# A depthwise 7x7 convolution re-tiled from four row blocks of 32 to six column phases of 21 rows

## The chip, the cores and the metric

One core of one Trainium2 chip runs the whole kernel in one launch. The metric is device time in microseconds (us) of that core, from the first to the last instruction and a little around it. Each of three runs gives one time; a profiled execution gives the trace that the rows below are read from. TensorE multiplies matrices, VectorE and ScalarE work element by element, GpSimd does small setup work and issues some transfers, SyncE only issues transfers. All transfers run on 16 DMA engines that the issuing queues share.

## What is computed

x has the shape (16, 224, 224, 32): sample, row, column, channel. Four layers follow each other, each `x = x + layer(group_norm(x))`, group_norm over 16 groups of two channels. The third layer is the one that the change is about, a depthwise convolution of 7 x 7 with bias, relu and a factor:

```python
def _L2_conv_ref(x, W, b):
    SIGMA = 1.5
    y = lax.conv_general_dilated(x, W, window_strides=(1, 1), padding='SAME', feature_group_count=C, ...)
    return jax.nn.relu(y + b) * SIGMA ** 2
...
x = x + _L0_conv_ref(_gn(x), ...)    # box sums at four scales, logarithms, slope
x = x + _L1_conv_ref(_gn(x), ...)    # cosine transform and FFT, 32 x 32 modes mixed, plus x @ W.T + b, relu
x = x + _L2_conv_ref(_gn(x), W, b)   # the 7 x 7 convolution
x = x + _L3_conv_ref(_gn(x), ...)    # cosine transform and FFT, 64 x 64 modes mixed
```

## The kernel before

Six stages run one after the other: pass_fractal (layer 0), mix_modes for 32 x 32 modes, pass_spectral (layer 1, the rest), pass_conv (layer 2, and the forward transform of layer 3), mix_modes for 64 x 64 modes, pass_inverse (layer 3, the rest). Between them data goes through DRAM: tmp_x holds x2 (out of pass_spectral) and x3 (out of pass_conv).

**Phases.** Columns are kept by phase: column y = NP * q + ph with NP = 4 phases and NY = 56 values of q. x2 lies in DRAM as (sample, row, phase, channel, q), x3 as (sample, row, channel group, phase, four channels, q). There are 8 channel groups (cg) of CG = 4 channels.

**pass_conv, loads.** Image rows are cut into NB = 9 blocks of RB = 26 rows; each block needs 3 rows more above and below, 32 in all. In SBUF the partitions are 4 phases x 32 rows, and the free dimension holds block, channel, q. `load(e, cg)` on SyncE issues one DMA for each phase (L1228): 32 partitions, for each of them 9 pieces of 4 * 56 * 4 = 896 bytes. `store(e, cg)` (L1234) issues one for each phase: 26 partitions with 9 pieces of 896 bytes. Both are issued when the group's four channels are added up (x3_ready): first the loads of group cg + 4 (X2 has four buffers), then the stores of cg (X3 has two buffers, freed by x3out).

**pass_conv, a channel.** VectorE normalises channel c + 2 into N2 (three instructions at L1417: the first block, the last, and the seven between, which differ in the coefficients of rows outside the image). N2 has a zero column on both sides. TensorE's `conv` (L1279) multiplies a 128 x 128 band matrix, which holds the column of weights for all phases, with N2 shifted by s = 0, 1, 2: three matmuls of 9 * 56 = 504 columns into one PSUM bank, c % 2. ScalarE applies relu with factor 2.25 and bias into Rl (L1384, relu_ready), and VectorE adds Rl and X2 into X3 (L1460, x3_ready). TensorE waits for relu_ready of channel c - 2 before it writes a bank again; ScalarE waits for x3_ready of c - 2.

**pass_conv, the previous sample.** In the same loop the previous sample's x3 is read back and transformed: ScalarE issues `reload` (L1337: two DMAs of 112 partitions, pieces of 3584 bytes), copies it to column order (`by_channel`, L1344), TensorE multiplies over rows (`over_rows`, L1289: 32 instructions of 128 columns for a group, PSUM banks 2 to 5, two buffers), ScalarE evicts that (`keep_rows_done`, L1352), and at the end of the sample come `over_columns` (L1301) and `keep_modes`. This happens once in three channels: by_channel at c % 3 == 1, reload, over_rows and VectorE's `statistics` at c % 3 == 2, the eviction at c % 3 == 0. Each engine takes its instructions in this order.

**Around it.** pass_spectral writes x2: VectorE adds a unit of 16 columns into XO, eight instructions of 128 elements (L1137), takes group statistics of the previous sample (L1104, 32 instructions a sample in units 0 to 7), and SyncE stores 2 * NP pieces, one a unit. pass_inverse reads x3 (X3 loads of SyncE), TensorE multiplies 2 * 224 columns (L1544), VectorE adds (L1590), GpSimd issues the output.

## Time and profile before

| | us |
|---|---|
| median of three runs | 7545.31 |
| lowest run | 7542.49 |
| highest run | 24241.59 |
| profiled run | 7550.94 |
| its span, first to last instruction | 7549.4 |

| engine | busy us | share of the span | instructions |
|---|---|---|---|
| TensorE matmul | 6634.7 | 88% | 36704 |
| VectorE | 5403.9 | 72% | 10761 |
| ScalarE | 4031.2 | 53% | 6054 |
| GpSimd | 326.8 | 4% | 274 |

PE is TensorE's matmuls and PEld its weight loads, DVE VectorE, ACT ScalarE, POOL GpSimd, SP SyncE; a q behind an engine's name is its queue, where transfers are issued. Names begin with the stage's letter: a_ for pass_fractal, b_ for mix_modes, c_ for pass_spectral, d_ for pass_conv, e_ for pass_inverse. Idle time of an engine that is not the bound costs nothing.

### The profile page before, as it was taken

The numbers are of one execution on the slowest core, as the hardware profiler recorded it, in microseconds if no ns is written. First come the engines' busy times: TensorE is split into PE (matmuls) and PEld (weight loads), VectorE is DVE, ScalarE is ACT, GpSimd is POOL, SyncE is SP. The second block draws the span as 40 slices with busy tenths as digits, with TensorE's granted clock in tenths as the row PEclk, the third lists the DMA queues.
The fourth block names the chain that finished last, engine by engine and source line by source line (L and its number), as shares of the span: only waits on it lengthen the run. The fifth ranks groups of instructions, "written<-read, shape, count | busy, mean of one in ns | idle before, by whom it ended". The sixth has DMA issues, their size and how long they took to land. (4 is left out here: it accounts for less than half of the span.)

```text
span 7549.4 us, 110163 instructions
## 1 busy us (share of the span) xinstructions
PE 6634.7 (88%) x36704; PEld 4279.4 (57%) x36704; DVE 5403.9 (72%) x10761; ACT 4031.2 (53%) x6054; POOL 326.8 (4%) x274
## 2 busy tenths in 40 slices
PE   5999999999999999589999979999999999635998
PEld 2555555555555555467777736666666666523444
DVE  8999999999999998547667755555555555266666
ACT  4998889898989899522222214343444434101221
POOL 0000000000000000010000000000000000000111
PEclk9999999999999999889999989999999999667999
DMA  2222222222222221466666677676767666399999
GB/s 84 75 75 75 75 75 75 75 75 75 75 75 75 75 75 36 154 186 215 195 194 215 214 198 178 165 183 163 181 163 185 169 174 161 115 326 274 359 358 336
DMA packets 664672, 1176.91 MB, mean 156 GB/s; under 512 B 201842, under 2 KB 511586, under 8 KB 651202
## 3 DMA queue, kind: packets, MB, share of 16 engines
q1 hardware_dynamic: 597442, 916.81, 39.5%
q10 hardware_dynamic: 47104, 140.54, 6.8%
q0 software_dynamic: 19712, 114.31, 3.8%
q8 instruction: 228, 3.74, 0.2%
q14 instruction: 186, 1.52, 0.1%
HBM read 706.59 MB, written 464.91 MB: 155 GB/s over the span
## 5 line engine op out<-in xcount | busy, mean ns | idle before, releaser
L454 PE MATMUL a_PS<-a_H,a_band 128*128 128x448 f32 x5120 | 2124.6, 570 | 269.3 <-DVE a_H L556 184.8
L454 PEld LDWEIGHTS a_PS<-a_H,a_band 128*128 128x128 f32 x5120 | 992.7, 200 | 1244.2 <-issue 1024.5
L1279 PE MATMUL d_PS<-d_N,d_Bd 128*128 128x504 f32 x3072 | 1370.5, 598 | 69.2 <-ACT d_R L1384 46.2
L369 ACT ACTIVATE a_L<-a_PS,a_eps 128x896 f32<-128x896 f32 x1024 | 1024.7, 1001 | 297.6 <-PE a_PS L454 297.1
L1279 PEld LDWEIGHTS d_PS<-d_N,d_Bd 128*128 128x128 f32 x3072 | 574.8, 193 | 721.4 <-issue 716.7
L1460 DVE TENSOR_TENSOR d_X<-d_R,d_X 128x504 f32<-128x504 f32 x512 | 347.9, 680 | 861.6 <-ACT d_R L1384 861.6
L378 ACT ACTIVATE a_X<-a_L,a_alp 128x224 f32<-128x224 f32 x1024 | 820.5, 802 | 16.5 <-DVE a_L L565 16.5
L1384 ACT ACTIVATE d_R<-d_PS,d_b 128x504 f32<-128x504 f32 x512 | 347.3, 681 | 763.9 <-PE d_PS L1279 670.6
L1137 DVE SCALAR_TENSOR_TENSOR c_XO<-c_PS,c_XC 128x128 f32<-128x128 f32 x1792 | 471.0, 408 | 319.9 <-PE c_PS L1009 319.9
L563 DVE TENSOR_TENSOR a_L<-a_L 128x1792 f32<-128x1792 f32 x256 | 517.3, 2021 | 183.3 <-ACT a_L L369 183.3
L1590 DVE TENSOR_TENSOR e_OUT<-e_PS,e_X 112x224 f32<-112x224 f32 x1024 | 417.4, 539 | 222.2 <-PE e_PS L1544 184.5
L1289 PEld LDWEIGHTS d_PS<-d_F,d_XP 112*112 112x112 f32 x4096 | 486.1, 184 | 96.7 <-issue 57.7
L1289 PE MATMUL d_PS<-d_F,d_XP 112*112 112x128 f32 x4096 | 491.3, 280 | 37.5 <-ACT d_XP L1344 37.5
L1009 PEld LDWEIGHTS c_PS<-c_Ws,c_XT 128*128 128x128 f32 x3584 | 420.7, 193 | 174.6 <-ACT c_XT L1060 165.6
L465 PEld LDWEIGHTS a_PS<-a_F,a_X 128*112 128x112 f32 x4096 | 444.5, 178 | 102.6 <-issue 100.4
L1417 DVE TENSOR_SCALAR d_N<-d_X,d_cf 128x56 f32<-128x56 f32 (+1 forms) x1536 | 482.2, 372 | 16.2 <-DMA d_X<-tmp_x 8.8
L604 DVE TENSOR_TENSOR a_run<-a_run,a_X 128x896 f32<-128x896 f32 x448 | 467.2, 1084 | 0.0
L1009 PE MATMUL c_PS<-c_Ws,c_XT 128*128 128x128 f32 x3584 | 463.4, 283 | 0.0
L1352 ACT ACTIVATE d_Zs<-d_PS 112x512 f32<-112x512 f32 x256 | 245.9, 1061 | 392.9 <-PE d_PS L1289 392.9
L1544 PE MATMUL e_PS<-e_V,e_G 128*112 128x448 f32 x1024 | 430.2, 564 | 11.2 <-DVE e_OUT L1590 10.1
L465 PE MATMUL a_PS<-a_F,a_X 128*112 128x64 f32 x4096 | 435.8, 260 | 4.6 <-ACT a_Zs L405 2.5
L1060 ACT ACTIVATE c_XT<-c_PS 128x512 f32<-128x512 f32 x448 | 243.9, 595 | 364.7 <-PE c_PS L995 360.8
(185 smaller groups left out, 7982.5 us busy)
## 6 DMA issues: line engine op xcount, KB each, us to landing
d_X<-tmp_x SPq DMA_DIRECT2D x512, 252.0 KB, 5.1
a_X<-in_x SPq DMA_DIRECT2D x32, 3584.0 KB, 11.6
c_XC<-tmp_x SPq DMA_DIRECT2D x224, 512.0 KB, 4.8
tmp_x<-d_X SPq DMA_DIRECT2D x512, 204.8 KB
tmp_x<-a_X SPq DMA_DIRECT2D x32, 3136.0 KB, 11.6
tmp_x<-c_XO SPq DMA_DIRECT2D x128, 784.0 KB, 6.9
d_XR<-tmp_x ACTq DMA_DIRECT2D x256, 392.0 KB, 5.0
e_X<-tmp_x SPq DMA_DIRECT2D x128, 784.0 KB, 15.2
```

What stands on the lines that cost most here:

```text
L369: act.activation(out, PS[:, b0:b0 + 2, 0:2 * W], ACT.Ln, bias=eps[:, 0:1]).then_inc(sem["ln_done"], 1)
L378: last = act.activation(X1[:, u % 4, :, k], L[:, u % 2, 0, :, k], ACT.Identity, scale=alp[:, 0, c:c + 1], bias=alp[:, 1, c:c + 1])
L454: last = pe.matmul(PS[:, 2 * (j % 2) + k, 0:2 * W], band[:, pos, :], Hb[:, u % 2, level, y1:y1 + HALF, :].rearrange("p y c -> p (y c)"), s ...
L465: last = pe.matmul(PS[0:YQ * CG, 4 + u % 2, yq * 64:yq * 64 + 64], X1[:, u % 4, yq * YQ:yq * YQ + YQ, :].rearrange("p y c -> p (y c)"), Fr ...
L563: steps.done(dve.tensor_tensor(lu[:, 0:2], lu[:, 0:2], lu[:, 2:4], ALU.subtract))
L604: steps.done(dve.tensor_tensor(run[:, j], slab(s, 0) if k == 1 else run[:, j], slab(s, k), op))
L1009: last = pe.matmul(PS[:, bank + h, j * P:j * P + P], XT[:, n % 2, h, j * P:j * P + P], Ws[:, par], start=False, stop=(j == 3))
L1137: last = dve.scalar_tensor_tensor(out=XO[:, par, t, ph, :, 4 * q:4 * q + 4].rearrange("p c y -> p y c"), in0=PS[:, 2 + 2 * (n % 2) + h, :] ...
L1279: last = pe.matmul(PS[:, c % 2, 0:NW], Bd[:, c * 3 + s, :], N2[:, c % 4, :, s:s + NY], start=(s == 0), stop=(s == 2))
L1289: last = pe.matmul(PS[0:HALF, 2 + 2 * (cg % 2) + yc, k * P:k * P + P], XP[:, cg % 2, k, t, 2 * yc:2 * yc + 2, :].rearrange("p k y -> p (k ...
L1417: last = dve.tensor_scalar(N2[:, c % 4, b0:b1, 1:1 + NY], X2[:, cg % 4, b0:b1, k, :], cf[:, v, 0, c:c + 1], cf[:, v, 1, c:c + 1], ALU.mult ...
L1544: last = pe.matmul(PS[0:R, 4 + 2 * (cp % 2) + t, 0:2 * W], Gr[:, t, :], V[:, cp % 4].rearrange("p k y -> p (k y)"), start=True, stop=True)
```

## The change

NP goes from 4 to 6, and RB from 26 to 15 with NB = 15 blocks; a phase needs RB + 6 = 21 rows, so three phases fill partitions 0 to 62 and three 64 to 126. 224 columns are 37 full sets of six and a tail of 2, so NY is 38 and the last q exists for two phases only (FULL = 37, TAIL = 2). A 7-wide window over 6 phases touches two neighbours, so a channel has two shifts: phases 0 to 2 come out at shift 0 and phases 3 to 5 one column on. 15 * 38 = 570 columns exceed a bank, so they are split into 8 and 7 blocks (BANK), two shifts each, ordered by bank, and each bank is signalled. A bias row is put into the bands at partition 63, which norm fills with the constant factor; 2.25 goes into the coefficients. The relu is gone from ScalarE: VectorE takes the maximum with zero and adds X2 in one instruction, for each bank and each half of the partitions. The norm goes to ScalarE, but for the last column, which VectorE does (norm_rim). conv takes PSUM banks 0 to 3, so over_rows has one buffer (banks 4 and 5). Loads are six DMAs of 21 partitions with 15 pieces of 608 bytes, stores six of 15 partitions with 15 pieces. pass_spectral and pass_inverse follow the new layout.

```diff
-NP = 4
-NY = W // NP
-NB = 9
-RB = 26
+NP = 6
+NY = -(-W // NP)
+FULL = W // NP
+TAIL = W % NP
+NB = 15
+RB = 15
 PADR = 3
+HR = RB + 2 * PADR
...
             def statistics(par, i):        # pass_spectral
                 t, g = divmod(i, G)
-                return dve.bn_stats(st.bn[:, t, g, :], XO[:, par, t, :, 2 * g:2 * g + 2, :].rearrange("p k c y -> p k (c y)"))
+                mine = XO[:, par, t, :, 2 * g:2 * g + 2, :]
+                dve.bn_stats(st.bn[:, t, g, :], mine[:, :, :, 0:FULL])
+                return dve.bn_stats(st.bn[:, T + t, g, :], mine[:, 0:TAIL, :, FULL])
...
                     for h in range(2):
-                        q = p + PAIRS * h
-                        for ph in range(NP):
+                        y0 = HALF * h + 16 * p
+                        for y in range(y0 // NP, (y0 + 15) // NP + 1):
+                            first, end = max(y0, NP * y), min(y0 + 16, NP * y + NP)
+                            cols = slice((first - y0) * C, (end - y0) * C)
                             last = dve.scalar_tensor_tensor(
-                                out=XO[:, par, t, ph, :, 4 * q:4 * q + 4].rearrange("p c y -> p y c"),
...
+                                out=XO[:, par, t, first - NP * y:end - NP * y, :, y].rearrange("p k c -> p (k c)"),
...
+    BANK = ((0, 8), (8, NB))
+    HALVES = (slice(0, P // 2), slice(P // 2, P))
...
             def load(e, cg):
                 for ph in range(NP):
-                    sp.dma_start(X2[32 * ph:32 * ph + 32, cg % 4].rearrange("r b c y -> r b (c y)"),
+                    sp.dma_start(X2[first_of(ph):first_of(ph) + HR, cg % 4].rearrange("r b c y -> r b (c y)"),
                                  blocks[e, ph, :, :, cg * CG * NY:(cg + 1) * CG * NY]).then_inc(x2in[cg % 4], 16)
 
             def store(e, cg):
                 for ph in range(NP):
-                    rows = slice(32 * ph + PADR, 32 * ph + PADR + RB)
+                    rows = slice(first_of(ph) + PADR, first_of(ph) + PADR + RB)
...
             def conv(e, c):
                 pe.wait_ge(sem["n2_ready"], e * C + (c + 1))
-                after(pe, sem["relu_ready"], e * C + (c - 1))
-                for s in range(3):
-                    last = pe.matmul(PS[:, c % 2, 0:NW], Bd[:, c * 3 + s, :], N2[:, c % 4, :, s:s + NY],
-                                     start=(s == 0), stop=(s == 2))
-                last.then_inc(sem["conv_ready"], 1)
+                pe.wait_ge(sem["rim_ready"], e * C + (c + 1))
+                after(pe, sem["x3_ready"], e * C + (c - 1))
+                for k, (b0, b1) in enumerate(BANK):
+                    for s in range(2):
+                        last = pe.matmul(PS[:, 2 * (c % 2) + k, 0:(b1 - b0) * NY], Bd[:, c * 2 + s, :],
+                                         N2[:, c % 4, b0:b1, s:s + NY], start=(s == 0), stop=(s == 1))
+                    last.then_inc(sem["conv_ready"], 1)
...
+            def norm(e, c):                # ScalarE, called for c + 2 ahead of all else in a channel's turn
+                cg, k = divmod(c, CG)
+                if c == 0:
+                    after(act, sem["cf_ready"], e + 1)
+                if k == 0:
+                    act.wait_ge(x2in[cg % 4], e * (32 * NP) + 16 * NP * (cg // 4 + 1))
+                after(act, sem["conv_ready"], e * (2 * C) + 2 * (c - 3))
+                for v, b0, b1 in ((1, 0, 1), (2, NB - 1, NB), (0, 1, NB - 1)):
+                    last = act.activation(N2[:, c % 4, b0:b1, 1:1 + FULL], X2[:, cg % 4, b0:b1, k, 0:FULL], ACT.Identity,
+                                          scale=cf[:, v, 0, c:c + 1], bias=cf[:, v, 1, c:c + 1])
+                last.then_inc(sem["n2_ready"], 1)
...
-                        act.wait_ge(sem["conv_ready"], e * C + (c + 1))
-                        after(act, sem["x3_ready"], e * C + (c - 1))
-                        act.activation(Rl[:, c % 2], PS[:, c % 2, 0:NW], ACT.Relu, scale=2.25,
-                                       bias=b2[:, c:c + 1]).then_inc(sem["relu_ready"], 1)
...
+            def norm_rim(e, c):            # VectorE
...
+                dve.scalar_tensor_tensor(out=N2[:, c % 4, :, 1 + FULL], in0=X2[:, cg % 4, :, k, FULL],
+                                         scalar=cf[:, 0, 0, c:c + 1], in1=rim[:, c, :], op0=ALU.mult,
+                                         op1=ALU.add).then_inc(sem["rim_ready"], 1)
+
+            def add(e, c):
+
+                cg, k = divmod(c, CG)
+                if k == 0:
+                    after(dve, x3out[cg % 2], e * (64 * NP) + (16 * NP) * (cg // 2))
+                for bank, (b0, b1) in enumerate(BANK):
+                    dve.wait_ge(sem["conv_ready"], e * (2 * C) + (2 * c + bank + 1))
+                    for h, rows in enumerate(HALVES):
+                        conv = PS[rows, 2 * (c % 2) + bank, 0:(b1 - b0) * NY].rearrange("p (b y) -> p b y", y=NY)
+                        last = dve.scalar_tensor_tensor(out=X3[rows, cg % 2, b0:b1, k, 0:NY - h], in0=conv[:, :, h:],
+                                                        scalar=0.0, in1=X2[rows, cg % 4, b0:b1, k, 0:NY - h],
+                                                        op0=ALU.max, op1=ALU.add)
+                last.then_inc(sem["x3_ready"], 1)
...
                 for t in range(T):         # by_channel
-                    last = act.activation(XP[:, cg % 2, :, t], XR[:, cg % 2, t].rearrange("p k c y -> p c k y"), ACT.Copy)
+                    whole, end = XP[:, cg % 2, :, t, 0:NP * FULL], XP[:, cg % 2, :, t, NP * FULL:W]
+                    act.activation(whole.rearrange("p c (k y) -> p c k y", k=NP),
+                                   XR[:, cg % 2, t, :, :, 0:FULL].rearrange("p k c y -> p c k y"), ACT.Copy)
+                    last = act.activation(end, XR[:, cg % 2, t, 0:TAIL, :, FULL].rearrange("p k c -> p c k"), ACT.Copy)
```

## Rows read from the trace of the kernel before

**Rows 1.** Three stretches: us, engines' busy us (instructions), granted clock, DMA share, GB/s

```profile
3236.00:4388.00 1152.00, 1087.06 (x8480) 841.49 (x8480) 765.75 (x2576) 313.63 (x576) 85.53 (x82) 0.96 0.63 203
4388.00:6568.00 2180.00, 2072.45 (x9408) 1324.39 (x9408) 1107.19 (x2900) 845.49 (x1088) 48.81 (x20) 0.96 0.66 168
6894.00:7549.00 655.00, 579.07 (x2048) 298.72 (x2048) 417.38 (x1024) 125.23 (x256) 67.42 (x128) 0.94 1.01 340
```

**Rows 2.** Timeline of SyncE's queue: start us, us, what; the same loads one sample apart

```profile
5531.85 1.87 SPq L1228 DMA_DIRECT2D d_X<-tmp_x  x4
...
5661.82 1.87 SPq L1228 DMA_DIRECT2D d_X<-tmp_x  x4
```

**Rows 3.** Groups of instructions over ten samples (4900 to 6198.5 us), TensorE's matmuls

```profile
L1279 PE MATMUL d_PS<-d_N,d_Bd 128*128 128x504 f32 x1923 | 858.1, 597 | 28.1 <-ACT d_R L1384 28.1
...
L1289 PE MATMUL d_PS<-d_F,d_XP 112*112 112x128 f32 x2560 | 292.6, 272 | 0.0
...
L1301 PE MATMUL d_PS<-d_D,d_Zs 112*128 112x64 f32 x1280 | 147.3, 273 | 0.0
```

**Rows 4.** Waits in the same ten samples: us in total, times, longest us

```profile
PE d_PS L1279 <- ACT d_R L1384: 28.1, 10, 3.3
```

**Rows 5.** DMA queues in the same ten samples: packets, MB, share of 16 engines

```profile
q1 hardware_dynamic: 176320, 149.70, 46.8%
q10 hardware_dynamic: 26346, 75.05, 21.2%
```

**Rows 6.** Timeline of TensorE in the loop

```profile
5446.77 3.66 PE L1289 MATMUL d_PS<-d_F,d_XP 112*112 112x128 f32 x32
5450.26 7.77 PE L1279 MATMUL d_PS<-d_N,d_Bd 128*128 128x504 f32 x18
```

**Rows 7.** Groups of instructions by form, whole span: busy us, mean ns of one

```profile
L1460 DVE TENSOR_TENSOR d_X<-d_R,d_X 128x504 f32<-128x504 f32 x512 | 347.9, 680 | 861.6 <-ACT d_R L1384 861.6
L1384 ACT ACTIVATE d_R<-d_PS,d_b 128x504 f32<-128x504 f32 x512 | 347.3, 681 | 763.9 <-PE d_PS L1279 670.6 <-issue 93.2
...
L396 ACT ACTIVATION_READ_ACCUMULATOR a_L<-a_X,a_total 128x1 f32 x512 | 99.7, 195 | 0.0
...
L797 DVE COPY b_Y<-b_PS 128x1024 f32<-128x1024 f32 x20 | 24.4, 1219 | 9.3 <-PE b_PS L823 9.1
```

**Rows 8.** Timeline of ScalarE in three channels

```profile
5439.35 1.93 ACT L1352 ACTIVATE d_Zs<-d_PS 112x512 f32<-112x512 f32 x2 [2.81 <-PE d_PS L1289]
...
5442.47 1.78 ACT L1344 ACTIVATE d_XP<-d_XR 112x896 f32<-112x896 f32 x2
...
5444.63 0.80 ACTq L1337 DMA_DIRECT2D d_XR<-tmp_x  x2
```

**Rows 9.** Two stretches after one issue of loads and stores, columns as in rows 1

```profile
5405.00:5408.00 3.00, 3.00 (x9) 1.36 (x8) 0.95 (x3) 0.68 (x1) 0.00 (x0) 1.00 1.12 222
5410.00:5411.00 1.00, 1.00 (x4) 0.53 (x3) 0.00 (x0) 0.00 (x0) 0.00 (x0) 1.00 0.87 286
```

**Rows 10.** Timeline of TensorE in the first sample of the conv stage

```profile
4404.33 12.84 PE L1279 MATMUL d_PS<-d_N,d_Bd 128*128 128x504 f32 x24 [20.83 <-DMA d_Bd<-in_bands]
4419.35 80.58 PE L1279 MATMUL d_PS<-d_N,d_Bd 128*128 128x504 f32 x186 [2.19 <-DVE d_N L1417]
```

**Rows 11.** Timeline of VectorE in the spectral stage

```profile
3704.09 2.11 DVE L1137 SCALAR_TENSOR_TENSOR c_XO<-c_PS,c_XC 128x128 f32<-128x128 f32 x8 [0.29 <-PE c_PS L1009]
3706.03 2.18 DVE L1104 BATCH_NORM_STATS2 c_st_bn<-c_XO 128x6 f32<-128x448 f32 x4
...
3730.89 2.11 DVE L1137 SCALAR_TENSOR_TENSOR c_XO<-c_PS,c_XC 128x128 f32<-128x128 f32 x8 [3.63 <-PE c_PS L1009]
```

**Rows 12.** Landings of tile d_X in the conv stage

```profile
DMA to landing us min/median/max: 3.2/5.1/22.1
```

**Rows 13.** Timeline of the queues: stores on SyncE, then reloads on ScalarE

```profile
5451.59 3.55 SPq L1234 DMA_DIRECT2D tmp_x<-d_X  x4
...
5455.74 1.20 ACTq L1337 DMA_DIRECT2D d_XR<-tmp_x  x2
```

More of the change, by code:

```diff
@@ L133, in dve_deviations @@
         steps.settle()
-        pairs = self.dev[:].rearrange("p s g k -> p (s g) k")
-        dve.scalar_tensor_tensor(out=pairs, in0=self.bn[:].rearrange("p s g v -> p (s g) v")[:, :, 2:6:3],
-                                 scalar=1.0 / self.count, in1=pairs, op0=ALU.mult,
-                                 op1=ALU.add).then_inc(sem, 1)
+        each = self.segments // len(self.counts)
+        for k, count in enumerate(self.counts):
+            of = slice(k * each, k * each + each)
+            pairs = self.dev[:, of].rearrange("p s g k -> p (s g) k")
+            last = dve.scalar_tensor_tensor(out=pairs, in0=self.bn[:, of].rearrange("p s g v -> p (s g) v")[:, :, 2:6:3],
+                                            scalar=1.0 / count, in1=pairs, op0=ALU.mult, op1=ALU.add)
+        last.then_inc(sem, 1)
     def pe_variance(self, pe, st, once, tile_of, sem):
@@ L1260, in _ @@
             for k in range(2):
[L1261 removed]
+                sp.wait_ge(x3out[k], B * (64 * NP))
         @block.gpsimd
@@ L1405, in factors @@
                 steps.settle()
-                for k in range(2):
-                    last = dve.tensor_scalar(cf[:, 1 + k], cf[:, 0], inside[:, k:k + 1], None, ALU.mult)
-                steps.done(last)
+                steps.done(dve.tensor_tensor(rim[:], ab[:, 1].unsqueeze(2).to_broadcast([P, C, NB]),
+                                             inside[:, 4:4 + NB].unsqueeze(1).to_broadcast([P, C, NB]), ALU.mult))
+                for v in range(3):
+                    dve.tensor_scalar(cf[:, v, 0], ab[:, 0], inside[:, v:v + 1], None, ALU.mult)
+                    last = dve.tensor_scalar(cf[:, v, 1], ab[:, 1], inside[:, v:v + 1], inside[:, 3:4], ALU.mult, ALU.add)
@@ L1450, in body @@
                     if c + 2 < C:
-                        norm(e, c + 2)
+                        norm_rim(e, c + 2)
                     elif more:
@@ L1455, in body @@
                             factors(e + 1)
[L1456 to L1461 removed]
+                        norm_rim(e + 1, c + 2 - C)
+                    add(e, c)
                 if prev is not None:
@@ L1467, in _ @@
             factors(0)
-            norm(0, 0)
-            norm(0, 1)
+            norm_rim(0, 0)
+            norm_rim(0, 1)
             turns(dve, body, steps, per_turn=keep.steps_d)
@@ L1534, in over_columns @@
                         half = slice(64 * k, 64 * k + 64)
-                        last = pe.matmul(PS[:, 2 * two + k, 0:W],
+                        last = pe.matmul(PS[:, 2 * two + k, 0:WY],
                                          UT[half, par].rearrange("b a h (q c) -> b (a h q) c", c=C // 2)[:, :, cp + two],
@@ L1656, in tables @@
     del t["F3all"]
-    block = np.arange(NB)[None, :] * RB - PADR + np.tile(np.arange(32), NP)[:, None]
-    t["inside"] = ((block >= 0) & (block < H))[:, [0, NB - 1]]
+    row = np.full(P, -H)
+    phase = np.full(P, NP)
+    for ph in range(NP):
+        first = (P // 2) * (ph // 3) + HR * (ph % 3)
+        row[first:first + HR], phase[first:first + HR] = np.arange(HR), ph
+    block = np.arange(NB)[None, :] * RB - PADR + row[:, None]
+    rows_in = (block >= 0) & (block < H)
+    spare = np.arange(P) == P // 2 - 1
+    t["inside"] = SIGMA2 * np.concatenate([(phase < NP)[:, None], rows_in[:, [0, NB - 1]], spare[:, None],
+                                           rows_in & (phase < TAIL)[:, None]], 1)
+    t["nil"] = np.zeros((1, 4 * NB * CG * NY))
     t["rowstat"] = np.full((H // 2, 1, P), ROWSTAT)
```

135 lines of the change are left out of this document (73 added, 62 removed).

## The prediction

> **What bounds the kernel now.** I cut the span into its stages first [rows 1]: the conv stage is 2180 us of 7549, with TensorE busy 2072 of them at granted clock 0.96 and the DMA engines' share at 0.66. The spectral stage (1152 us) and the inverse stage (655 us, DMA share 1.01) are touched too, the other three are not.
>
> In the conv stage's steady loop one sample lasts 129.9 us (5661.82 - 5531.85) [rows 2], 16.2 us for each of its eight channel groups. Over ten samples the groups of instructions [rows 3] give TensorE 85.8 us a sample on the shifted matmuls of L1279, 29.3 on L1289 and 14.7 on L1301: 129.8 together, so TensorE is the bound. Its longest wait for another engine, for ScalarE's relu, is 28.1 us in ten samples [rows 4], and nobody waits for a DMA there. But the 16 DMA engines stand at 46.8 + 21.2 = 68% [rows 5]: if TensorE is taken down, that is what lies beneath.
>
> **TensorE's part.** Every f32 matmul is two instructions. 18 of them with 504 columns take 7.77 us from first start to last end [rows 6]; less the last one's 0.598 that is 17 steps of 0.422 us, 0.837 ns a column. Before, a channel has 6 instructions of 504 columns: 2.53 us. After, it has 4 of 304 and 4 of 266, 2280 columns: 1.91 us. That saves 0.62 us on 32 channels, 20 us a sample. That the weight loads stay hidden at 266 columns is shown by L1289: 32 instructions of only 128 columns take 3.66 us, 0.11 each [rows 6]. TensorE's floor is then 109.9 us a sample, 13.7 a group; over 16 samples 320 us less.
>
> **ScalarE.** It loses the relu (0.681 us for 504 elements from PSUM) and gets three norm activations. For the one of 481 elements I take 0.66; each of 37 elements lies between 0.195 (the smallest ScalarE row) and 0.681 [rows 7]; by size I take 0.25, and 1.05 us for the three, since starts overlap. by_channel gains two copies of 8 elements, 0.25. Over three channels: eviction 1.93, three norms 3.15, by_channel 1.78 + 0.25, two DMA issues 0.80 [rows 8], waits 0.8 at most: 8.7 us, against 9.3 of TensorE (5.7 of conv, 3.6 of L1289). It fits, barely; at 0.68 a small one it would be 11.3 and bind at 120 us a sample. The row products have one buffer now; their eviction (1.93) runs beside three convs (5.7).
>
> **VectorE.** It loses three norms and an add a channel and gets norm_rim and four adds from PSUM. 1024 elements from PSUM took 1.219 us and 504 took 0.680 [rows 7]: 1.04 ns an element and 0.157 fixed. The four adds have 1125 elements: 1.17 + 0.63 = 1.8 us; a rim of 15 is 0.16. With the statistics of every third channel (2.2 us, as the same shape in [rows 11]) three channels take 8.1 us, a sample 80, with the small steps some 86. Off the path. What changes is the cover: TensorE reuses a bank when the add is done, no longer when the relu is, so a VectorE that waits for x3out (a store's end) stops TensorE two channels later.
>
> **DMA, where I choose.** Ten samples show 176320 packets on SyncE's queue [rows 5]. They have 320 loads of 32 x 9 = 288 pieces (896 B) and 320 stores of 26 x 9 = 234: 167040. The other 9280 are 29 a pair, completions; the reloads' queue has 26346, close to 160 x (112 + 16) + 40 x (128 + 16) = 26240, 16 for each DMA. 29 = 16 + 13 fits a load of 32 rows split over 16 engines and a store of 26 rows over 13. The busy share agrees: 0.87 where only stores are left, 1.12 in a mix [rows 9]. Four heights (32, 112 and 128 to 16, 26 to 13) fit "the largest divisor up to 16". By that, a load of 21 rows runs on 7 engines and a store of 15 rows on 15, and as stores of four DMAs together still leave engines free, it is always the same ones.
> The Trainium skill, DMA: Bandwidth & Descriptors, section Why a DMA increments its semaphore by 16 and not by 1, states this very rule and that the lowest-numbered engines are taken. The trace agrees as far as 26 rows go.
>
> A group then has 6 x 21 x 15 = 1890 load pieces and 6 x 225 = 1350 store pieces of 608 B. The seven busy engines carry 270 + 90 = 360 each, where now an engine has 72 + 72 = 144. Price of a piece: 286 GB/s over 13 engines [rows 9] is 40.7 ns for 896 B. By bytes, 608 B are 27.6 ns, at equal cost 40.7; I take 32. Mixed reads and writes now stretch a packet to 46.8% x 16 x 1298.5 us / 176320 = 55 ns, 1.35 times; with nine engines free of loads most of that should go, and I take 35 ns. Reloads and mode stores are 21.2% x 129.9 = 27.5 us a sample on every engine, 3.4 a group. Sum: 360 x 0.035 + 3.4 = 16.0 us a group, **128 us a sample**, above TensorE's 109.9 and at about today's 129.9. Ends: 360 x 0.0276 + 2.4 = 12.3 us (TensorE binds, 110 a sample) and 360 x 0.055 + 3.5 = 23.3 (186 a sample).
>
> The loop through x3out stays under that: the add of group g+2 needs store g, which queues behind six loads. A landing took 3.2 us at least [rows 12], 2.5 beyond its own 18 packets; with the queue's 16.0 and four adds with statistics (4 x 1.96 + 2.2 = 10) that is 28.5 us in two periods, 14.3.
>
> **Conv stage sum.** 15 x (128 - 129.9) = -29. The first sample, without reloads, takes 8 x 12.6 = 101 us against 93 (two stretches of 12.8 and 80.6 [rows 10]): +8. The 20.8 us wait for the bands [rows 10] gets a third fewer bytes but a slower load ahead of it: 0. Conv: -21.
>
> **Spectral stage.** In its first four units of a sample VectorE has 2.11 + 2.18 us back to back, with 0.29 of wait; later it waits up to 3.63 for TensorE [rows 11]. After, the eviction of a unit has 6.7 pieces for 8 with the same 1024 elements (0.13 fixed a piece): -0.17. Statistics gain four of 4 elements at 0.12 to 0.16: +0.55. With rounding +0.4 on four units; TensorE gets 8 more small instructions at 0.11, 0.9. Per sample +2.5 at most, I take 2.1; 16 samples are +34, the tail +4: +38 (10 to 60). Twelve stores instead of eight, one a unit, end two units before they are waited for: hidden.
>
> **Inverse stage.** It sits at DMA share 1.01, and its X3 loads grow by 228/224 = 1.8%; were that all of it, 12 us. With output and modes unchanged +6 (0 to 12). The matmuls of 456 columns hide under it.
>
> **Total**: 7549.4 - 21 + 38 + 6 = 7572. The profiled run's time is 7551, the median 7545: **7570 us**.
>
> **Rivals.**
> A. Loads spread wider, TensorE binds. 16 and 13 completions also fit "half the rows, at most 16", so 21 rows on 10 or 11: 189 + 90 pieces, 13.2 us a group. Conv -324, rest +44: 7269 us, with some coupling 7250 to 7390. For it: TensorE is 98% busy and all else fits under 110. Against: 112 and 128 rows also fit the divisor. The same time comes if a piece costs under 29 ns. Chance 0.31.
> B. The slower side: the seven engines' price. At 41 ns a piece (what 896 B cost now) the sum is 18.2 a group, 145 a sample: 15 x 15.5 + 8 + 11 for the first sample + 44 is 7845 us, ends 7700 to 8400. For it: the 55 ns of the mix are measured, and no 608 B piece is. SyncE's issue already blocks: four stores 3.55 us, and ScalarE's two issues behind them 1.20 [rows 13] instead of 0.80 [rows 8], so a full queue also holds ScalarE. Against: nine engines idle. It decides from 38 ns on (137 us a sample). Chance 0.33.
> C. My forecast, 117 to 137 us a sample, 7400 to 7700. Chance 0.36.
>
> A difference under 2% (151 us) is about what a measurement here can't tell from none. Faster by more: 0.31, within: 0.36, slower: 0.33. To leave out two in ten the range goes from A's 7250 well into B: 7250 to 7900; C alone has 7400 to 7700.
>
> **What would show it.** C: 7 + 15 completions for a load and a store on SyncE's queue; TensorE well under 90% busy in the loop; VectorE or ScalarE waiting for DMAs; a DMA share near 0.5 with everything waiting on it; the conv matmuls at 61 us a sample; long issues on SyncE. A: a sample of 110 us, TensorE above 97%; then the step from 26 rows to 21 was wrong. B: the same as C with a sample over 137 us. The forecast fails most easily in the price of a piece: each ns is 2.9 us a sample, 43 us in all.

## The result and the profile after

| | before | after |
|---|---|---|
| median us | 7545.4 | 7817.17 |
| profiled execution's span, us | 7549.4 | 7827.9 |

The ratio is 1.0362, 95% interval 1.0342 to 1.0382: 3.6% slower, inside the range on record, on rival B's side of it. One of the four runs of the kernel before took 24,242 us, for which nothing here shows a cause; the ratio leaves it out.

The windows by stage of the changed kernel, columns as in rows 1 (the third is mix_modes for 64 x 64 modes, between the conv and the inverse stage):

```profile
3236.00:4392.00 1156.00, 1096.62 (x8608) 852.96 (x8608) 778.54 (x2849) 313.11 (x576) 85.36 (x83) 0.97 0.66 201
4392.00:6840.00 2448.00, 1957.38 (x10432) 1644.33 (x10432) 1399.73 (x3507) 1191.47 (x2368) 49.03 (x19) 0.86 0.64 155
6840.00:7167.00 327.00, 92.53 (x4096) 89.50 (x4096) 217.57 (x98) 16.38 (x16) 6.92 (x1) 0.65 0.88 308
7167.00:7828.00 661.00, 582.35 (x2048) 296.93 (x2048) 423.88 (x1024) 126.95 (x256) 67.09 (x128) 0.95 1.01 340
```

Against [rows 1] the spectral stage has +4 us, the inverse stage +6 and the conv stage +268 (2448 for 2180). TensorE is busy 80% of the conv stage, no longer 95%, at a granted clock of 0.86, no longer 0.96. All that has to be explained lies in the conv stage.

How long a sample is can be read from the copy that closes each one, here from the summaries of that line in the kernels before and after (number of copies, shortest/median/longest ns, first to last start):

```profile
L1465 DVE COPY k_bcol<-d_PS x13: 157/159/159, 4756.4 to 6313.7; 128x1 f32 x13
```

```profile
L1520 DVE COPY k_bcol<-d_PS x11: 157/158/159, 4825.2 to 6286.0; 128x1 f32 x11
```

Before: 1557.3 / 12 = 129.8 us. After: 1460.8 / 10 = 146.1. (Some expectations below put the changed kernel's sample at 142 us, from one short sample; 146.1 is the mean of ten.) From the first of these copies to the last of all, 15 samples on, it is 2158.6 us against 1939.2, +219. The other 49 come ahead of it: the second sample's first matmul starts 141.9 us into the stage instead of 104.2, which is 38 for the first sample, and the second has the other 11.

The queues and the longest waits in 1300 us of the steady loop, after (for [rows 5] and [rows 4]):

```profile
DMA packets 264124, 209.12 MB, mean 161 GB/s; under 512 B 12301, under 2 KB 243556, under 8 KB 264036
...
q1 hardware_dynamic: 240708, 140.64, 46.8%
q10 hardware_dynamic: 23328, 67.76, 19.3%
```

```profile
DVE d_X L1475 <- DMA tmp_x<-d_X: 200.6, 45, 8.5
PE d_PS L1301 <- DVE d_X L1475: 197.8, 49, 10.2
...
ACT d_N L1398 <- issue: 112.6, 18, 12.4
...
ACT d_N L1398 <- DVE d_cf L1450: 70.8, 9, 7.9
```

VectorE's addition waits for stores of x3 (200.6 us in some nine samples), and TensorE waits for VectorE for nearly the same time (197.8): this is the lost cover the prediction named. ScalarE has two waits of its own. "issue" (up to 12.4 us at a time) is its wait for all stores of a sample at channel 1, and the norms are queued behind it. With d_cf (7.9 us a sample) it waits for the next sample's factors.

The split over engines can be counted. The window has 426 loads, 428 stores, 144 reloads and 34 mode stores; with 7, 15, 16 and 16 completions each that is 2982 + 6420 + 2304 + 544 = 12250 small packets, and 12301 are under 512 B. With 10 for a load (rival A) it would be 13,528. So a load runs on seven engines. Which seven, the trace does not name.

One sample on SyncE's queue, issues of loads (L1247) and stores (L1253), six DMAs each: start, us that the queue was held, what:

```profile
5404.81 5.69 SPq L1247 DMA_DIRECT2D d_X<-tmp_x  x6
5410.68 5.68 SPq L1253 DMA_DIRECT2D tmp_x<-d_X  x6
5429.27 8.11 SPq L1247 DMA_DIRECT2D d_X<-tmp_x  x6
...
5461.52 6.67 SPq L1247 DMA_DIRECT2D d_X<-tmp_x  x6
5468.37 9.31 SPq L1253 DMA_DIRECT2D tmp_x<-d_X  x6
5477.92 9.43 SPq L1247 DMA_DIRECT2D d_X<-tmp_x  x6
...
5521.53 5.71 SPq L1247 DMA_DIRECT2D d_X<-tmp_x  x6
```

The six groups in the middle of this sample take 12.4 to 17.8 us, 15.4 in the mean (5461.52 to 5477.92 is 16.4), and the forecast had 16.0 for each. The group at the sample's start takes 24.5 (5404.81 to 5429.27), the one at its end 25.4 (from 5521.53 to 5546.93).

### The profile page after: what moved, and what is told of

Its sections match the earlier page's. It is cut to its first block and busy times, and to the rows that moved or that the text cites. A ratio compares the mean times of both kernels' runs of the same rounds, so it can differ in the third digit from the quotient of the medians.

```text
span 7827.9 us, 116173 instructions
## 1 busy us (share of the span) xinstructions
PE 6532.3 (83%) x37856; PEld 4610.7 (59%) x37856; DVE 5714.4 (73%) x11641; ACT 4376.9 (56%) x7334; POOL 326.6 (4%) x275
## 5 line engine op out<-in xcount | busy, mean ns | idle before, releaser
L1301 PE MATMUL d_PS<-d_N,d_Bd 128*128 128x304 f32 (+1 forms) x4096 | 1209.4, 453 | 407.3 <-DVE d_X L1475 334.3
L1475 DVE SCALAR_TENSOR_TENSOR d_X<-d_PS,d_X 64x304 f32<-64x304 f32 (+3 forms) x2048 | 919.1, 449 | 707.8 <-DMA tmp_x<-d_X 354.0
L1301 PEld LDWEIGHTS d_PS<-d_N,d_Bd 128*128 128x128 f32 x4096 | 853.3, 215 | 693.7 <-issue 376.5
L1398 ACT ACTIVATE d_N<-d_X,d_cf 128x37 f32<-128x37 f32 (+1 forms) x1536 | 701.1, 529 | 590.8 <-issue 192.8
L1152 DVE SCALAR_TENSOR_TENSOR c_XO<-c_PS,c_XC 128x192 f32<-128x192 f32 (+2 forms) x1504 | 444.5, 425 | 308.3 <-PE c_PS L1019 308.2
L1646 DVE TENSOR_TENSOR e_OUT<-e_PS,e_X 112x228 f32<-112x228 f32 x1024 | 423.9, 546 | 222.1 <-PE e_PS L1600 165.6
L1600 PE MATMUL e_PS<-e_V,e_G 128*112 128x456 f32 x1024 | 433.2, 567 | 11.9 <-DVE e_OUT L1646 10.8
L1627 ACT ACTIVATE e_V<-e_PS 128x456 f32<-128x456 f32 x256 | 126.9, 548 | 511.5 <-PE e_PS L1591 511.5
```

Source lines behind the costliest of these rows:

```text
L1301: last = pe.matmul(PS[:, 2 * (c % 2) + k, 0:(b1 - b0) * NY], Bd[:, c * 2 + s, :], N2[:, c % 4, b0:b1, s:s + NY], start=(s == 0), stop=(s = ...
L1398: last = act.activation(N2[:, c % 4, b0:b1, 1:1 + FULL], X2[:, cg % 4, b0:b1, k, 0:FULL], ACT.Identity, scale=cf[:, v, 0, c:c + 1], bias=c ...
L1475: last = dve.scalar_tensor_tensor(out=X3[rows, cg % 2, b0:b1, k, 0:NY - h], in0=conv[:, :, h:], scalar=0.0, in1=X2[rows, cg % 4, b0:b1, k, ...
L1600: last = pe.matmul(PS[0:R, 4 + 2 * (cp % 2) + t, 0:2 * WY], Gr[:, t, :], V[:, cp % 4].rearrange("p k y -> p (k y)"), start=True, stop=True)
L1646: last = dve.tensor_tensor(OUT[:, par, t, :, 2 * cp + c].rearrange("p (y k) -> p k y", k=NP), PS[0:R, 4 + 2 * (cp % 2) + t, c * WY:c * WY ...
```

## The experiments

Short names: S, a sample is as long as the work of the few engines that carry the loads. O, the order of issues and waits makes them stand idle at times. The expectations also use Q (the order in SyncE's queue), D (ScalarE's wait for all stores), P (the rows that a transfer writes) and M (all pieces in flight, reads and writes mixed). Unless another stretch is named, rows and sums are from 4976 to 6276 us.

**Loads of 16 + 5 rows.** All 16 engines get load pieces.

```diff
-                    sp.dma_start(X2[first_of(ph):first_of(ph) + HR, cg % 4]...
+                    for r0, r1 in ((0, 16), (16, HR)):
+                        sp.dma_start(X2[first_of(ph) + r0:first_of(ph) + r1, cg % 4]...
```

> Only each phase's load is split into two DMAs, of 16 rows and of 5. By the divisor rule the first runs on 16 engines, the second on 5: 30 + ... pieces, i.e. 15 a phase on every engine and 15 more on the five lowest, so the busiest engine carries 180 load pieces a group instead of 270, with the stores 270 instead of 360. Theory S (the piece count of the busiest engines sets the time in the middle of a sample): the six middle groups, 92 us of the 142 us sample in the changed kernel, fall by 90 pieces x 41 ns = 3.7 us each towards TensorE's 13, the sample to 120-126, the time to 7520-7620. Theory Q (only the order in the queue matters, stores behind loads): the same bytes stand ahead of the stores, little changes, 7750-7820. Theory D (the wait for all of a sample's stores at its first channels, some 12 us a sample): 7700-7800, since only the last queue gets shorter.

Measured: 7919.23 us, ratio 1.0498 (1.0481 to 1.0516), 102 us slower than the change itself; a sample 151.7.

```profile
q1 hardware_dynamic: 234210, 133.56, 62.4%
```

A packet took 62.4% x 16 x 1300 / 234210 = 55 ns where it took 40 (46.8% likewise). The work was spread, and each piece became dearer by more than the spreading gave. None of the three theories had expected a longer time.

**A third of the load bytes.**

```diff
+                    nb = NB if isinstance(e, int) and e == 0 else 5
-                    sp.dma_start(X2[first_of(ph):first_of(ph) + HR, cg % 4]...
+                    sp.dma_start(X2[first_of(ph):first_of(ph) + HR, cg % 4, 0:nb]...
```

> From the second sample on a load brings only 5 of the 15 row blocks (the rest of X2 keeps the first sample's data), still six DMAs of 21 rows, so on the same engines but with 90 load pieces on each instead of 270. It shows what is left when the DMA engines are out of the way. Theory S: TensorE binds in the middle groups, 13 us each; what is left above 110 us a sample is the two edges. Sample 112-122, time 7350-7500. If ScalarE or VectorE were the real bound, the sample would stay above 130 and the time above 7650.

Measured: 7437.32 us, 0.986 (0.9843 to 0.9876); a sample 120.7. The wait for stores is all but gone, ScalarE's two are not:

```profile
ACT d_N L1399 <- DVE d_cf L1451: 86.5, 11, 7.9
ACT d_N L1399 <- issue: 85.9, 28, 7.9
PE d_PS L1302 <- DVE d_X L1476: 58.0, 10, 7.3
...
DVE d_X L1476 <- DMA tmp_x<-d_X: 4.6, 6, 1.3
```

So transfers cost the changed kernel some 25 us a sample, and 11 stay above the forecast's floor of 109.9, part of them ScalarE's waits for the factors and for the last stores.

**ScalarE waits by group.** Its wait for all stores at channel 1 goes; each reload waits for its own group's stores.

```diff
             def reload(e, cg):
+                act.wait_ge(x3out[cg % 2], e * (64 * NP) + 16 * NP * (cg // 2 + 1))
...
-                            for k in range(2):
-                                act.wait_ge(x3out[k], prev * (64 * NP) + 64 * NP)
```

> Only ScalarE's wait ahead of the reloads is changed: instead of waiting at channel 1 for all eight stores of the previous sample, each reload waits for its own group's store, which landed long ago for the first ones. Theory D (this wait now has norm queued behind it and starves TensorE at the start of every sample): ScalarE's idle time of 12 us there goes, 8-12 us a sample come back if nothing else takes over, time 7630-7690. Theory S alone: the queue was not empty at that point, the gain is what the engines idled, at most a few us, time 7750-7817.

Measured: 7808.25 us, 1.0352 (1.0335 to 1.037); a sample 146.8.

```profile
PE d_PS L1301 <- DVE d_X L1474: 221.1, 52, 12.2
...
DVE d_X L1474 <- DMA tmp_x<-d_X: 205.4, 47, 8.9
...
ACT d_N L1399 <- issue: 4.8, 11, 0.7
```

ScalarE's wait fell from 112.6 us to 4.8 and nothing came of it: TensorE now waits 221.1 for VectorE instead of 197.8. The stores come as late as before, and the next one in line waits for them.

**Stores issued ahead of loads.**

```diff
                     sp.wait_ge(sem["x3_ready"], e * C + (cg + 1) * CG)
+                    store(e, cg)
                     if cg < 4:
...
-                    store(e, cg)
```

> Only SyncE's order is changed: a group's six stores are issued ahead of its six loads. Same pieces on the same engines. Theory Q: VectorE's 354 us of waits for x3out vanish and ScalarE's wait at the sample's start shrinks from 12 to some 5 us; middle groups fall from 16.4 to about the engines' own 15-16 us. Sample 128-134, time 7600-7700. Theory S in its strict form: the work of the busiest engines is the same 360 pieces, so the time moves to a wait for loads, 7780-7830.

Measured: 7652.56 us, 1.0143 (1.0126 to 1.016), 165 us less than the change; a sample 135.1.

```profile
PE d_PS L1301 <- DVE d_X L1475: 147.8, 42, 9.7
DVE d_X L1475 <- DMA tmp_x<-d_X: 137.5, 36, 9.6
...
ACT d_N L1398 <- issue: 43.9, 22, 4.4
```

One line moved on one queue gives back 60% of the loss, at the same bytes and pieces a sample, split the same way. So the place of the stores behind six loads was a large part of it.

**Narrower loads in the kernel before.** Four loads of 32 rows become eight of 16, on the same 16 engines with the same 896 B pieces.

```diff
+                    for r0 in (0, 16):
-                    sp.dma_start(X2[32 * ph:32 * ph + 32, cg % 4]...
+                        sp.dma_start(X2[32 * ph + r0:32 * ph + r0 + 16, cg % 4]...
```

> The kernel before, with each phase's load of 32 rows split into two DMAs of 16 rows: the same pieces, still on all 16 engines, 18 an engine and phase. Only the rows that are written at one time halve. After the first four runs there are two readings of why 16 engines on 16 rows made things worse (55 us ns a packet instead of 40). Theory P (what limits is how many rows of SBUF a transfer lands in at a time): pieces slow here too, from 55 ns a packet to 65-80, the busy share of SyncE's queue rises from 0.47 to 0.55-0.65, the landing of a group gets longer; the sample stays near 130 us as TensorE binds, or goes up to 140, time 7540-7700. Theory M (reads and writes of DRAM in a mix limit): packet price and share as in the kernel before, 0.46-0.48, time 7540-7560.

Measured: 7602.09 us, 1.0073 (1.0056 to 1.009); a sample 133.0.

```profile
q1 hardware_dynamic: 176866, 145.95, 59.5%
```

59.5% x 16 x 1300 / 176866 = 70 ns a packet, 55 before. So a piece became dearer with engines, pieces and bytes alike, when a DMA wrote half as many rows and there were twice as many DMAs. Which of the two does it was not separated; theory P says the rows. The Trainium skill, SBUF — State Buffer, section Door 1: The DMA port swizzle, says why that could be: four neighbouring partitions share a port, so 16 rows reach four ports and 32 rows eight. The price agrees in its direction; that it is the ports, no run here shows.

**All three edges mended.** Stores first, ScalarE's waits by group, and the next sample's factors computed at the start of channel 30 instead of behind its end's steps.

```diff
                     cg, k = divmod(c, CG)
+                    if e is not None and more and c + 2 == C:
+                        dve.wait_ge(sem["n2_ready"], e * C + C)
+                        factors(e + 1)
...
-                        if c + 2 == C:
-                            dve.wait_ge(sem["n2_ready"], e * C + C)
-                            factors(e + 1)
```

> The changed kernel with three edits of order together: stores ahead of loads (7653 us alone), each reload waiting for its own store only (7808 alone), and the next sample's factors computed by VectorE at the start of channel 30 instead of after the variance, which ScalarE's norm waits 7.9 us for in every sample. Same pieces on the same seven engines. Theory S: with the order mended the seven engines are busy all the time, 8 x (360 x 0.042 + 3.4) = 148 us by mixed prices, 8 x (360 x 0.031 + 3.0) = 113 by unmixed ones; the 133 of stores first falls by at most 5, time 7570-7650. Theory O (order and waits are the whole loss, TensorE's 110 us are in reach): sample 115-120, time 7380-7460.

Measured: 7574.81 us, 1.0033 (1.0016 to 1.005); 242 us less than the change.

```profile
L1519 DVE COPY k_bcol<-d_PS x13: 157/157/160, 4782.9 to 6339.7; 128x1 f32 x13
```

```profile
q1 hardware_dynamic: 269838, 157.68, 52.9%
q10 hardware_dynamic: 26250, 75.90, 21.0%
```

A sample is 1556.8 / 12 = 129.7 us. How long pieces took, by their size, in the same 1300 us of each trace (mean ns, counts in thousands):

```
               608 B          896 B          1216 B
before           -            57.5 (168)       -
b1_rows16        -            74.3 (163)       -
after          41.7 (232)       -              -
e1_split16     58.1 (220)       -              -
e4_storesfirst 42.5 (252)       -              -
e5_edges       42.0 (259)       -              -
e9_pairs       48.4 (90)        -            74.9 (63)
```

The seven engines' work in a sample is 2160 load and 720 store pieces and the other queue's share. For e5_edges: 2880 x 42.0 ns + 21.0% x 129.7 = 148 us, 1.14 of the sample. For e4_storesfirst it is 1.11 of 135.1, for the change 120 + 28 = 148 us, 1.01 of 146.1. What a full engine counts can be read where nearly all that is in flight is loads, here in e5_edges (columns as in rows 1):

```profile
5406.00:5411.00 5.00, 5.00 (x39) 4.72 (x39) 2.96 (x10) 1.51 (x4) 0.00 (x0) 1.00 0.50 127
```

The change has the same 0.50 and 127 GB/s from 5485 to 5489 us. A share of 0.50 is 8.0 packets in flight, 1.15 on each of seven engines: packets on one engine overlap, and 16 busy engines of the kernel before had counted 1.12 each [rows 9]. At 127 GB/s a piece leaves each of seven engines every 33.5 ns. So with the edges mended the seven count as full (S), and in the change they stood idle for about a ninth of the time (O). SyncE's queue had no packet in flight for 16.9% of the change's loop, 4.6% of e4_storesfirst's and 2.2% of e5_edges'.

That is not the same as waiting for loads. In the mended kernel VectorE still waits for stores, 12.7 us a sample, and ScalarE hardly at all for loads (2.5 us in ten samples):

```profile
DVE d_X L1474 <- DMA tmp_x<-d_X: 127.2, 33, 9.8
```

The stores share the engines with the loads, and X3 has two buffers. A third one, which would let the stores come later, was not tried.

**Half of the loads issued by GpSimd**, alone and with the edges mended:

```diff
+            def load(e, cg):                      # GpSimd
+                for ph in range(NP // 2, NP):
+                    pool.dma_start(X2[first_of(ph):first_of(ph) + HR, cg % 4]...).then_inc(x2up[cg % 4], 16)
```

> The changed kernel with the loads of the upper three phases (partitions 64 to 126) issued by GpSimd instead of SyncE, nothing else. Their pieces need not fall on SyncE's seven engines and they no longer stand ahead of the stores in its queue, and lower and upper rows are written at the same time. Theory S and P: the busiest engines carry 135 + 90 pieces of SyncE's queue and a share of GpSimd's; the middle groups approach TensorE's 13 us, sample 122-130, time 7500-7640. If the total of pieces in flight is the limit (theory M), the price rises as in the split into 16 and 5 rows and the time stays over 7750.

> Both together: the upper loads from GpSimd and the three edits of order. Theory S: DMA no longer binds, TensorE's 110 us a sample and what is left of the edges, 113-120, time 7350-7460, under both kernels. Theory M: 7600 or more.

Measured: 7834.38 us, 1.0384 (1.0366 to 1.0402), a sample 144.6; and 7607.14, 1.0072 (1.0053 to 1.0091), a sample 133.4. Both are no better than with SyncE alone. GpSimd's queue of the first:

```profile
q1 hardware_dynamic: 173347, 100.56, 35.7%
q10 hardware_dynamic: 23618, 68.29, 19.6%
q0 software_dynamic: 27649, 41.74, 17.1%
```

Of its 41.74 MB, 38.6 went in 9073 packets of 4256 B, seven pieces in one, which took 336 ns on average: 48 a piece. Theories S and P had expected 7500 to 7640 and 7350 to 7460 here and fell both times; M's two forecasts, over 7750 and 7600 or more, held. Neither this queue nor its way of packing helps.

The two runs also say what SyncE's hold is. In e5_edges SyncE was held for 1050 of 1300 us by 12 DMAs a group, in e7_pool_edges for 934 by nine, since each store held it 1.22 us there for 0.91. In e8_floor below, with the stores unchanged and the loads cut to a third, a store held it 0.67. So the hold is not a fixed price of a DMA: it grows with what is in flight.

**Edges mended, and a third of the load bytes.** The floor under e5_edges.

> The kernel with its edges mended (stores ahead of loads, per-group wait, factors at channel 30; 7575 us, 129.6 us a sample), in which from the second sample on a load brings only the first 5 of its 15 blocks, so the transfers' own work is mostly out of the way (the output is not the reference's, since 10 of 15 blocks of x2 stay those of the first sample). Theory S (129.6 us is the work of the seven engines that carry the loads): a sample falls to what TensorE and its waits for VectorE and ScalarE allow, 110 to 116 us (forecast floor 109.9; with the edges not mended it was 120.8), total near 7350. Rival (129.6 is a chain of waits between TensorE, VectorE and ScalarE, with the transfers beside it): a sample stays above 125 us, total above 7500.

Measured: 7337.77 us, 0.973 (0.9712 to 0.9749); a sample 115.8 (1504.9 / 13). The 14 us between 129.7 and 115.8 are thus the loads', and the rival, a chain of waits between the engines alone, is out. Seven full engines and a limit on all pieces in flight (M) are not told apart here, as both have less to carry. What remains is 6 us above 109.9, or 10 above the 105.5 that the kernel before leads to when its order is mended (b2_edges). The longest wait of TensorE's matmuls in it:

```profile
PE d_PS L1302 <- DVE d_X L1475: 87.5, 10, 9.1
```

That is one wait a sample, of up to 9 us.

**Edges mended, two channel groups in one load.** Half as many pieces of twice the size, in two slots instead of four.

```diff
-        X2 = z.sb("X2", [P, 4, NB, CG, NY])
+        X2 = z.sb("X2", [P, 2, NB, 2 * CG, NY])
...
-                    if cg < 4:
-                        load(e, cg + 4)
+                    if cg % 2 == 0:
+                        continue
+                    if cg < 4:
+                        load(e, cg // 2 + 2)
```

> The kernel with its edges mended, in which a load brings eight channels at once into one of two slots instead of four channels into one of four: the same bytes, rows and seven engines, but 180 pieces of 1,216 bytes for each engine and pair of groups in place of 360 of 608. Theory 'a price per piece': 896 bytes took 55.1 ns and 608 bytes 42.3 ns, a line through these gives 69 ns for 1,216; a sample's 2,160 load and 720 store pieces on each of the seven (149 us by the same count now) become 1,080 x 69 + 720 x 42.3 + 27 = 132 us, so 129.6 x 132 / 149 = 115 us a sample, total near 7350, unless loads that come in bursts of two groups make VectorE or ScalarE wait for them. Rival 'a price per byte' (the rows' way into SBUF sets the pace): 127 to 131 us a sample, total 7540 to 7600. If bursts hurt more than the pieces help: over 7600, with waits of ScalarE for x2.

Measured: 7963.29 us, 1.0565 (1.0529 to 1.0601); a sample 155.7. The third case of the expectation came, the bursts:

```profile
ACT d_N L1400 <- DMA d_X<-tmp_x: 354.0, 32, 15.6
DVE d_N L1462 <- DMA d_X<-tmp_x: 241.9, 32, 13.4
```

The line through two sizes failed too. A piece of 1216 B took 74.9 ns, not 69, and stores rose to 48.4: 1080 x 74.9 + 720 x 48.4 + 28 = 144 us of work, where 132 was expected and 148 was there. A piece costs nearly by its bytes, so larger pieces take little work away; in this form the bursts cost far more.

**The kernel before with two of the edge edits.** Stores first, waits by group.

> The kernel before with two of the edge edits: SyncE issues a group's stores ahead of its loads, and ScalarE waits for each group's own stores ahead of its reload instead of for all stores at channel 1. Its engines that carry loads (13 of 16) were counted at 1.12 to 1.15 of the span in the steady loop, so theory 'the kernel before is held by the work of its engines' expects under 0.5 per cent: 7510 to 7550. Rival 'its order costs it too, as it does the changed kernel's': a gain of 5 us a sample or more, under 7470.

Measured: 7472.75 us, 0.9914 (0.9895 to 0.9933). It beats both kernels. A sample is 125.4 us. Group of L1279 in its 1300 us, and the stretch itself:

```profile
L1279 PE MATMUL d_PS<-d_N,d_Bd 128*128 128x504 f32 x1986 | 870.6, 590 | 0.0
```

```profile
4976.00:6276.00 1300.00, 1300.00 (x6099) 830.28 (x6099) 716.33 (x1879) 544.52 (x701) 32.19 (x11) 1.00 0.72 179
```

No idle time is left before the matmuls, where the kernel before had 28.1 in ten samples [rows 4]; the granted clock is 1.00 where the same stretch of the kernel before had 0.99, and a matmul takes 590 ns, not 597 [rows 3]. The TensorE of the kernel before was not quite full. The sums of its groups (129.8 us a sample) held rows that overlap; counted once, it was busy 1270.42 us of the 1298.5. Where the rest went, at one sample's start in the kernel before, timeline and window:

```profile
5415.17 9.54 PE L1279 MATMUL d_PS<-d_N,d_Bd 128*128 128x504 f32 x18 [2.90 <-ACT d_R L1384]
```

```profile
5415.17:5424.71 9.54, 9.54 (x20) 4.24 (x21) 6.21 (x16) 3.47 (x5) 0.00 (x0) 0.82 0.71 177
```

TensorE was idle for 2.90 us, and behind that the granted clock stood at its lower level for 3.4 us: 18 matmul instructions took 9.54 us for the 7.77 of [rows 6]. That is 4.7 us, and b2_edges gained 4.4 a sample. The first theory's expectation, under 0.5%, fell. The rival's "under 7470" was missed by 3 us, its gain of 5 us a sample by 0.6; its mechanism held.

**VectorE waits for both banks.** The signal for each bank has no effect.

```diff
-                    dve.wait_ge(sem["conv_ready"], e * (2 * C) + (2 * c + bank + 1))
+                    dve.wait_ge(sem["conv_ready"], e * (2 * C) + (2 * c + 2))
```

> The changed kernel in which VectorE waits for the second bank of a channel ahead of its first addition too, so a bank is no longer signalled for itself. TensorE then has the second bank's two matmuls (about 0.5 us) between VectorE's start and the one it had. Theory S (a sample is held by the transfers of x2, x3 and their order): VectorE's additions of 1.8 us a channel wait for transfers anyhow, so the time moves by under 25 us (7790 to 7850). Rival (the chain TensorE, VectorE, TensorE sets the pace of a channel): 0.5 us x 512 channels = 256 us more, near 8070; half of that, 130 us, where it binds in half of the channels.

Measured: 7836.46 us, 1.0392 (1.0374 to 1.0409), 19 us over the change's 7817, with intervals of the ratio that overlap, and inside theory S's range. The bank signal that the change brings is worth almost nothing while transfers set the pace.

## Why the prediction was right and where it failed

The number was 7570, the time 7817. The range held it, but the likeliest case was C, a sample of 117 to 137 us, and 146.1 came: rival B's side, close to B's 145 and 7845. It was the width of the range that held the result, and B's number was met for a reason that is not B's, as the points below show.

- **Loads on seven engines, stores on fifteen**: right, by the count of small packets, and the 127 GB/s and 0.50 of loads alone fit seven. Rival A is out.
- **Price of a piece**: 35 ns was taken, and it was about right. It had been built on a rate (286 GB/s over 13 engines), and as a rate loads alone came to 33.5 ns for each of the seven engines, the whole mix in e5_edges to (129.7 - 27.2) / 2880 = 35.6. The 41.7 ns of the table are how long a packet took, not how far apart they came: 41.7 / 1.15 = 36.3. B's 41 ns was such a rate too, and was too high. The prediction's 1.35 for the mix divided a duration (55 ns) by a rate (40.7), so part of it was only overlap.
- **The sum of pieces**: 360 x 41.7 ns + 3.4 = 18.4 us a group, 147 a sample, looks like the whole answer to 146.1, and it is not: e5_edges has the same duration of a piece and needs 129.7. The forecast of 128 for full engines was right to 2 us, in the kernel whose order was mended.
- **"The loop through x3out stays under that, 14.3"**: this step failed. With the edges (next point) it cost 16.4 us a sample (146.1 - 129.7) and 242 us in all, of which the stores' place alone is 165. The working had a store behind the queue's 16.0 us and 2.5 of landing, 18.5. It gave no time to SyncE's being held while it issues, though rival B's text had the 3.55 us of four stores [rows 13]: in the sample shown, six loads held it 5.4 to 9.4 us, and only then was a store issued. VectorE in mid-sample:

```profile
5473.45 1.83 DVE L1475 SCALAR_TENSOR_TENSOR d_X<-d_PS,d_X 64x304 f32<-64x304 f32 x4 [0.18 <-PE d_PS L1301]
...
5483.53 1.84 DVE L1475 SCALAR_TENSOR_TENSOR d_X<-d_PS,d_X 64x304 f32<-64x304 f32 x4 [7.97 <-DMA tmp_x<-d_X]
```

  The group whose loads were issued at 5461.52 had its stores issued from 5468.37 on, and the addition that needs them started at 5483.53: 22.0 us in place of 18.5. With 10 us of additions the loop is 32.0 / 2 = 16.0 a group, right at the queue's pace, where any lateness is passed on. SyncE was held for nearly all of that group: 6.67 us for loads, 9.31 for stores, of 16.4.
- **The sample's edges**: not in the working at all, which had eight like groups. From the last addition of one group to that of the next, mean of nine samples (us; group 0 is a sample's first):

```
group             0     1     2     3     4     5     6     7
before         19.1  13.7  14.7  16.1  13.6  14.7  16.1  21.8
after          24.9  11.4  19.6  16.5  16.1  19.0  12.8  26.0
e4_storesfirst 23.2  11.4  13.5  13.4  17.4  17.4  12.8  25.8
e5_edges       24.8  11.4  13.5  13.0  17.3  17.7  12.7  19.3
e8_floor       22.8  11.3  13.5  12.1  11.4  13.5  12.1  19.3
```

  Groups 7 and 0 are long in every kernel; the change lengthened them by 10 us against the kernel before. Stores first gave back most of what it did in groups 2 and 3, behind the edge, and the other two edits 6.5 us in group 7. ScalarE at the edge, in the change:

```profile
5534.86 1.41 ACT L1398 ACTIVATE d_N<-d_X,d_cf 128x37 f32<-128x37 f32 x3 [7.86 <-DVE d_cf L1450]
...
5563.81 1.85 ACTq L1359 DMA_DIRECT2D d_XR<-tmp_x  x4
5565.84 4.01 ACT L1398 ACTIVATE d_N<-d_X,d_cf 128x37 f32<-128x37 f32 x9 [12.17 <-issue]
```

  With the norm moved to ScalarE, two waits that were harmless before stand ahead of it: for the factors, and (12.17 us) for the last stores of the sample. The prediction had priced ScalarE by its busy time alone. Without the second of them nothing was gained (e3_groupwait); with the stores first, ending both was worth 5.4 us a sample (135.1 to 129.7), and which of the two it was is told only by the group: the factors are wanted in group 7.
- **ScalarE and VectorE**: four additions 1.83 to 1.84 us (1.8 forecast), rim 0.25 (0.16), three norms 1.41 (1.05), by_channel 1.87 for the two whole copies and 0.4 for the two ends. Eviction, norms and by_channel of three channels make 1.94 + 4.23 + 2.27 = 8.4 us on ScalarE for 7.1 forecast. In e8_floor, where three channels have 10.9 us (115.8 x 3 / 32), that did not bind.
- **TensorE**: 24 instructions (three channels) of the conv took 5.94 us at a granted clock of 1.00, first start to last end (5.7 was forecast between starts): right. The floor of 109.9 came out of sums of overlapping rows; less the same 20 us, b2_edges' 125.4 gives 105.5, and the lowest sample measured is e8_floor's 115.8. That waits also cost clock was not in the working: in the change TensorE was idle for 8.12 us before 5422.30, and the next 9.5 us had a granted clock of 0.83.
- **First sample**: +8 forecast, +38 measured. The wait for the bands grew from 20.8 to 27.6 us, against the 0 taken. Then TensorE stood 9.9 us while VectorE waited 10.4 for the second group's loads, and the third group's first addition waited 17 us for the first group's stores, issued behind its loads:

```profile
4414.86 9.76 PE L1301 MATMUL d_PS<-d_N,d_Bd 128*128 128x304 f32 x32 [27.58 <-DMA d_Bd<-in_bands]
```

```profile
4463.45 1.84 DVE L1475 SCALAR_TENSOR_TENSOR d_X<-d_PS,d_X 64x304 f32<-64x304 f32 x4 [17.07 <-DMA tmp_x<-d_X]
```

- **Spectral stage**: +38 forecast, below its own lower end of 10 with +4. VectorE's busy time rose by 12.8 us only (778.54 for 765.75 in rows 1), since the starts of the small statistics overlap with their neighbours' ends, and its idle time behind TensorE in the stage fell from 319.9 us to 308.3, which took most of that.
- **Inverse stage**: +6 forecast, +6 measured, at DMA share 1.01.

In sum: C's bound, the work of the engines that carry loads, was right, and its 128 us is what the mended kernel runs to 2 us; the loss is the order, which C had held to be covered. Three small edits undo 242 of its 272 us and leave a change worth nothing (1.0033). Against the kernel before with the first two of these edits (0.9914) it is even then 1.2% slower. The floor that it lowers on TensorE lies under the one that it raises in the transfers, 7338 against 7575 us.

Open: whether the mended kernel is held by the seven engines, by the few rows that they write or by all pieces in flight, and how much a third buffer for X3 would cover. The count says the seven are full, yet neither 16 engines nor a second queue made it faster. A layout with more rows to a DMA would tell; none was tried. Why the kernel with GpSimd's loads alone has its stores nearly as late as before (VectorE waits 175.4 us for them, 200.6 in the change) was not settled either.

## What to carry to other kernels

Count on how many engines a transfer's rows split, and price a loop through a buffer with the time that the issuing queue is held, not only with the landing. Take a packet's price from bytes a second over the engines that carry it, since durations overlap. Stores that free a buffer go ahead of loads that are wanted later. When work is moved to an engine, list the waits that already stand in its program: they now hold the moved work. Before a saving on a full engine is spent on more and narrower transfers, measure its worth with the transfers cut down (here 7338 against 7575 us).

## What the runs showed that was not expected

- The same 896 B piece on the same 16 engines took 57.5 ns when a DMA wrote 32 rows and 74.3 when it wrote 16 (with twice the DMAs). The 608 B piece took 41.7 ns in the change and 58.1 when each load was split into 16 + 5 rows.
- A piece costs nearly by bytes: 41.7 to 48.4 ns for 608 B, 74.9 for 1216.
- Six issues held SyncE for 5.4 to 9.4 us in the sample shown, where four had held it 3.55 [rows 13]; the hold grows with what is in flight.
- Two edits of order were worth 0.9% in the kernel before too, though its TensorE seemed full: one gap of 2.9 us a sample cost 4.7 with the clock.
